# Softmax sums of an attention kernel: GpSimd's share of the adds cut from a half to a quarter, with a third accumulator, and the last broadcast copied by ScalarE

## The diff under test

A third accumulator `accg` is GpSimd's alone. GpSimd now takes the chunks j with j mod 4 = 3; VectorE takes the other three of four, in two accumulators. The first chunk that reaches an accumulator is copied into it, as before. The sums over partitions take three accumulators, six products in place of four. The copy of the spread reciprocal from PSUM to `z` moves from VectorE to ScalarE.

```diff
+    accg = sbt("accg", [128, 1024], F32)
...
-                    aeng = "vector" if sp == 0 else "gpsimd"
-                    actr = sDVE if sp == 0 else sPL
+                    if j % 4 == 3:
+                        aeng, actr, ab, abuf = "gpsimd", sPL, 2, accg[:, :]
+                    elif j % 4 == 1:
+                        aeng, actr, ab, abuf = "vector", sDVE, 1, acc[:, 1024:2048]
+                    else:
+                        aeng, actr, ab, abuf = "vector", sDVE, 0, acc[:, 0:1024]
                     W(aeng, sACT, act_e)
...
-                    if j < 2:
-                        acc_last[j] = OP(aeng, actr, "tensor_copy",
-                                         acc[:, sp * 1024:(sp + 1) * 1024], eb)
+                    if not acc_init[ab]:
+                        acc_init[ab] = True
+                        acc_last[ab] = OP(aeng, actr, "tensor_copy", abuf, eb)
                     else:
-                        acc_last[sp] = OP(aeng, actr, "tensor_add",
-                                          acc[:, sp * 1024:(sp + 1) * 1024],
-                                          acc[:, sp * 1024:(sp + 1) * 1024], eb)
...
+                        acc_last[ab] = OP(aeng, actr, "tensor_add", abuf, abuf, eb)
...
                     MM(tail, onec[:, :],
                        acc[:, 1024 + half * 512:1024 + (half + 1) * 512],
+                       start=False, stop=False)
+                    MM(tail, onec[:, :], accg[:, half * 512:(half + 1) * 512],
                        start=False, stop=True)
...
-                W("vector", sPE, pe_bc)
-                rbc_val = OP("vector", sDVE, "tensor_copy", z[:, 0:1024],
-                             PA[:, 3072:4096])
-                tail_free_dve = rbc_val
+                W("scalar", sPE, pe_bc)
+                tail_free_act = OP("scalar", sACT, "copy", z[:, 0:1024],
+                                   PA[:, 3072:4096])
+                tail_free_dve = dve_recip
                 W("vector", sPE, pe_ctx_last)
-                W("vector", sDVE, rbc_val)
+                W("vector", sACT, tail_free_act)
```

More of the change, by code:

```diff
@@ L273, in build_nc @@
     tail_free_dve = 0
-    acc_guard = [0, 0]
+    tail_free_act = 0
+    acc_guard = [(None, 0), (None, 0), (None, 0)]
     pe_sums_prev = 0
@@ L337, in phase_p2 @@
     def phase_p2(g):
-        nonlocal ctx_evac_done, tail_free_dve, pe_sums_prev
+        nonlocal ctx_evac_done, tail_free_dve, tail_free_act, pe_sums_prev
         W("scalar", sGZ, last_zg)
@@ L359, in phase_p2 @@
                 W("gpsimd", sPE, pe_sums_prev)
-                acc_last = [0, 0]
+                acc_last = [0, 0, 0]
+                acc_init = [False, False, False]
                 def emit_scores(j):
@@ L387, in phase_p2 @@
                     spsum_free[sp] = act_e
-                    aeng = "vector" if sp == 0 else "gpsimd"
-                    actr = sDVE if sp == 0 else sPL
-                    W(aeng, sACT, act_e)
-                    W(aeng, actr, acc_guard[sp])
-                    if j < 2:
-                        acc_last[j] = OP(aeng, actr, "tensor_copy",
-                                         acc[:, sp * 1024:(sp + 1) * 1024], eb)
-                    else:
-                        acc_last[sp] = OP(aeng, actr, "tensor_add",
-                                          acc[:, sp * 1024:(sp + 1) * 1024],
-                                          acc[:, sp * 1024:(sp + 1) * 1024], eb)
-                    acc_guard[sp] = acc_last[sp]
-                    ebuf_free_acc[eslot] = (actr, acc_last[sp])
+                    if j % 4 == 3:
[4 more added lines that the diff above has]
+                        aeng, actr, ab, abuf = "vector", sDVE, 0, acc[:, 0:1024]
+                    W(aeng, sACT, act_e)
+                    gct, gvv = acc_guard[ab]
+                    if gct is not None:
+                        W(aeng, gct, gvv)
+                    if not acc_init[ab]:
+                        acc_init[ab] = True
+                        acc_last[ab] = OP(aeng, actr, "tensor_copy", abuf, eb)
+                    else:
+                        acc_last[ab] = OP(aeng, actr, "tensor_add", abuf, abuf, eb)
+                    acc_guard[ab] = (actr, acc_last[ab])
+                    ebuf_free_acc[eslot] = (actr, acc_last[ab])
                     vchunk = kvw[:, base + 4096 + j * 128:base + 4096 + (j + 1) * 128]
@@ L410, in phase_p2 @@
                 pe_ctx_last = sPE.v
-                W("tensor", sDVE, acc_last[0])
-                W("tensor", sPL, acc_last[1])
+                W("tensor", sDVE, max(acc_last[0], acc_last[1]))
+                W("tensor", sPL, acc_last[2])
                 W("tensor", sDVE, tail_free_dve)
+                W("tensor", sACT, tail_free_act)
                 for half in range(2):
```

## What the kernel has to compute

```python
q = rope(x @ Wq.T)                      # 32 heads of 128
K = k_cache[block_table]; V = v_cache[block_table]   # 8 kv heads, 4096 keys
attn = softmax(q @ K.T / sqrt(128))     # 4 query heads share a kv head
ctx = attn @ V
x = layernorm(x + ctx @ Wo.T)
x = layernorm(x + x @ w)                # w: int8 kernel of 512 rows, repeated 8 times
```

## The kernel as it stood

| | before |
|---|---|
| three timed runs | 10086.94, 10392.23, 10471.39 us |
| the profiled execution | 10081.02 us, span 10079.5 us |
| TensorE busy (matmul) | 5608.0 us (56%) |
| VectorE busy | 3894.2 us (39%) |
| GpSimd busy | 2817.8 us (28%) |
| ScalarE busy | 2336.1 us (23%) |
| chain that ended last | PE 36%, POOL 26%, DMA 9%, DVE 9% |
| granted TensorE clock, every core | 0.873 of full speed |

### One profiled run, no edit

One profiled execution on the slowest core, in us unless ns is written; L12 is line 12 of the kernel. 1 busy time (PEld: TensorE's weight loads), 2 busy tenths in 40 slices (PEclk: granted clock), 3 DMA queues, 4 the chain that ended last, 5 costly groups with the idle time before them and its releaser, 6 DMA issues.

```text
span 10079.5 us, 70431 instructions; the slowest of 8 cores (10025.3 to 10079.5 us)
## 1 busy us (share of the span) xinstructions
PE 5608.0 (56%) x25472; PEld 2444.8 (24%) x25472; DVE 3894.2 (39%) x2224; ACT 2336.1 (23%) x2216; POOL 2817.8 (28%) x1064
## 2 busy tenths in 40 slices
PE   0000028666603567666765766667476666837778
PEld 0000013111102522111362211127131111713333
DVE  0000003667610225776522466761246766121222
ACT  0000001545400003554300354540024554000000
POOL 0000001666510003666500366650026666000000
PEclk9999999888856789888887988889798888968889
DMA  9999763000067332001034200103420010342221
GB/s 110 123 151 133 165 144 109 17 13 13 9 147 178 139 131 67 9 17 34 26 142 131 71 17 17 34 9 138 140 84 17 17 34 1 131 128 67 84 73 70
DMA packets 820117, 791.05 MB, mean 78 GB/s; under 512 B 706625, under 2 KB 772162, under 8 KB 777282
## 3 DMA queue, kind: packets, MB, share of 16 engines
q1 hardware_dynamic: 813570, 664.90, 22.2%
q0 software_dynamic: 6208, 121.64, 9.5%
HBM read 583.05 MB, written 260.05 MB: 84 GB/s over the span
## 4 chain that ended last, share of the span: by engine, by line
PE 36%; POOL 26%; DMA 9%; DVE 9%; another core or an unknown queue 8%; SPq 7%; issue 3%; ACT 2%; POOLq 0%; ACTq 0%; DVEq 0%
PE PA L177 36%; POOL acc L170 26%; SPq L163 7%; DVE recip L170 4%; DVE z L170 3%; DMA wqT_s<-slab 2%; DMA woT_s<-slab 2%; DMA x1b_s<-z 1%; ACT ebuf L170 1%; DMA z<-x_in 1%; DVE attnb L170 1%; DVE xcar L170 1%; ACT qraw L170 1%; DMA slab<-vc_in,idx 1%
## 5 line engine op out<-in xcount | busy, mean ns | idle before, releaser
L170 POOL TENSOR_TENSOR acc<-acc,ebuf 128x1024 f32<-128x1024 f32 x960 | 2729.7, 2843 | 367.3 <-ACT ebuf L170 245.1
L170 ACT ACTIVATE ebuf<-PA,konst 128x1024 bf16<-128x1024 f32 x2048 | 2241.3, 1114 | 2100.8 <-PE PA L177 1477.4
L170 DVE TENSOR_TENSOR acc<-acc,ebuf 128x1024 f32<-128x1024 f32 x960 | 2463.6, 2566 | 581.4 <-ACT ebuf L170 581.4
L177 PE MATMUL PA<-xcar,slab 128*128 128x512 bf16 x4096 | 916.1, 382 | 1980.8 <-DMA slab<-wqT_s 1980.8
L177 PE MATMUL PA<-ebuf,kvw 128*128 128x512 bf16 x4096 | 1294.9, 399 | 918.5 <-ACT ebuf L170 810.8
L177 PE MATMUL PA<-qTar,kvw 128*128 128x512 bf16 x4096 | 1332.8, 413 | 10.1 <-DVE qTar L170 10.1
L177 PE MATMUL PA<-slab,xcar 128*128 128x256 bf16 x8192 | 903.7, 274 | 391.4 <-DMA slab<-woT_s 382.5
L177 PE MATMUL PA<-kvw,xcar 128*128 128x512 bf16 x4096 | 893.6, 382 | 374.4 <-DMA xcar<-x1b_s 374.4
L170 DVE TENSOR_TENSOR z<-PA,sing 128x512 f32<-128x512 f32 x128 | 88.5, 691 | 2420.9 <-PE PA L177 2420.9
L177 PEld LDWEIGHTS PA<-xcar,slab 128*128 128x128 bf16 x4096 | 402.6, 98 | 2450.5 <-issue 1996.5
L170 POOL CAST acc<-ebuf 128x1024 f32<-128x1024 bf16 x64 | 66.5, 1039 | 3294.8 <-ACT ebuf L170 3274.0
(11 more groups left out here) (31 smaller groups left out, 1045.6 us busy)
## 6 DMA issues: line engine op xcount, KB each, us to landing
slab<-wqT_s SPq DMA_DIRECT2D x128, 1024.0 KB, 4.9
slab<-woT_s SPq DMA_DIRECT2D x64, 2048.0 KB, 7.8
wq_s<-wq_in POOLq DMA_DIRECT2D x4, 8192.0 KB, 231.0
wo_s<-wo_in POOLq DMA_DIRECT2D x4, 8192.0 KB, 227.3
wqT_s<-slab SPq DMA_DIRECT2D x32, 1024.0 KB, 8.0
kvw<-vg_s SPq DMA_DIRECT2D x32, 1024.0 KB, 5.5
woT_s<-slab SPq DMA_DIRECT2D x32, 1024.0 KB, 7.1
z<-x_in SPq DMA_DIRECT2D x16, 2048.0 KB, 7.6
```

What stands on the lines that cost most here:

```text
L170: getattr(e, m)(*a, **kw2).then_inc(c.h, 1))
L177: e.matmul(o, l, r, start=st, stop=sp).then_inc(c.h, 1))
```

## Timing with the edit

New time over old: 0.9728, so faster.

| | before | after |
|---|---|---|
| ratio of the undisturbed times, 95% interval | 1 | 0.9728 [0.9705, 0.975] |
| median of ten timed runs each | 10142.68 us | 10039.49 us |
| lowest of ten | 10085.81 us | 9786.86 us |
| profiled execution (slowest core's span) | 10081.02 us (10079.5 us) | 9823.8 us (9822.3 us) |
| GpSimd busy | 2817.8 us | 1297.8 us |

The kernel became 2.7% faster. Part of the executions of both kernels ran at a lower clock, which is why the medians lie closer together than the ratio; applied to the 10087 us from which the forecast started, the ratio gives about 9,813 us.

What follows compares the result with a forecast made beforehand. The prediction took GpSimd's adds, 6.14 us per four chunks, to bound the attention stage. Saving 4.6 us on chunks and 0.1 us on the copy, less 2.65 us of sums, nets 2.0 us a pass: 9,960 us, range 9,830 to 10,250.

Steps and rivals of the forecast that it cites:

- What bounds the stage: GpSimd's adds, back to back: Attention stage: GpSimd's adds start every 3.07 us, 6.14 us for four chunks, while TensorE, ScalarE and VectorE wait.
- While GpSimd's add runs, VectorE gets about one add done.: Group of four chunks: one VectorE add during GpSimd's 2.9 us, two alone in 2.5 us, about 5.4 us.
- The forecast's second reason: Exponent buffer reused three chunks later: GpSimd add 2.9 us, two exponentials of about 1.1 us, with hand-overs about 5.4 us.
- The saving over the chunks: Chunk adds of a pass: 0.75 us a group over seven groups, less a first write become copy, about 4.6 us saved.
- The two added products in the sums: Column sums after the last add: six products instead of four take about 2.65 us more, wholly on the chain.
- The copy on ScalarE: Copy of the spread reciprocal: ScalarE's in place of VectorE's 1.24 us gains 0.1 us.
- The way to the other side, two of three VectorE adds at 2.77 us: Chunk adds: collisions make a group about 6.9 us, a pass 9 us longer, near 10,650 us; slower by over 2%: 0.11.
- The sum: Whole attention pass: net saving 2.0 us, times 64 passes, 130 us off 10,087 us.

## Afterwards

### Why the gain came, and why it was twice the forecast

**The main cause.** VectorE's and GpSimd's float32 adds run one after the other, not side by side, so what a group of four chunks costs is the sum of both engines' turns, and the change swaps a dear turn for a cheap one. A turn is counted from the end of the add that had its turn before. GpSimd's is 1.98 to 1.99 us of its 2.12 us; VectorE's is 1.08 us behind a GpSimd add and about 1.14 us behind one of its own. Before, four chunks held two of each: 2 x (1.99 + 1.08) = 6.14 us. After, one and three: 1.98 + 3.36 = 5.34 us, where 3.36 us is VectorE's run of three. That is 0.80 us a group; with the dearer column sums taken off, a pass (32 chunks, 64 passes in all) fell by 4.4 us, 282 us in all.

Two kernels show it. With all adds on VectorE alone, the chunks of a pass fell from 46.87 to 43.33 us (and the whole pass from 64.76 to 57.61 us, the rest in cheaper column sums), so GpSimd's help was worth less than nothing. With VectorE's adds cut to an eighth of their columns and GpSimd's half of the chunks kept as in the kernel before, GpSimd's adds fell from a median of 2.92 us to 2.12 us and a pass from 69.16 to 59.54 us: what set the pace was not how many adds GpSimd did, but that both engines' adds had to take turns.

**What bounds the stage: GpSimd's adds, back to back.** Right as the chain of waits showed it, but read one level too shallow. GpSimd was always inside an instruction, yet some 0.8 us of each 2.92 us was a wait that the profile counts as busy.

**"While GpSimd's add runs, VectorE gets about one add done."** This step failed as a mechanism. VectorE gets almost nothing done: in the kernel before, its add that started inside a GpSimd add ended 1.08 us after it. The number for a group came out nearly right (5.4 us forecast, 5.34 us measured) by luck, since two errors cancel: the forecast gave VectorE one add for nothing that takes a turn of 1.08 us, and charged GpSimd's add at 2.9 us, 0.9 us of which is the end of VectorE's run before it and so was counted twice.

The forecast's second reason was the loop over the three exponent buffers: a GpSimd add, then two exponentials that need its buffer, about 5.4 us. A loop through the buffers does stand in the chain of waits after: one GpSimd add, three exponentials, one run of products and one VectorE add make 10.67 us for eight chunks, or 5.34 us a group. But its two adds are there at their stretched lengths, 2.85 and 2.62 us, and each has begun 0.86 and 1.52 us before the other engine's add ends. So it is the turns that hold them and not a missing buffer. This is read from the trace; no run gave the buffers more room.

**The saving over the chunks: 4.6 us forecast, about 5.8 us measured.** From the copy to the column sums a pass fell by 6.07 us, 0.2 us of it the shorter copy. The forecast took 0.75 us a group over seven groups and then took something off because GpSimd's first write of a pass becomes a cheap copy; but it was a copy of 1.04 us in the kernel before as well, and the eighth group was not in the sum, so there was nothing to take off. The measured 6.14 - 5.34 = 0.80 us a group, over seven, makes 5.6 us.

**The two added products in the sums: 2.65 us forecast, 1.70 us measured.** Mis-sized. The forecast priced the added products at the mean of the four before, 5.30 / 4 = 1.32 us; measured, the two made the sums 1.70 us longer, 0.85 us each. That mean mixes two levels of the clock, and what six products take beyond four lies at the end, where the clock has risen. The column sums of one pass in windows of the trace (us of the window, its length, busy us and count of each engine, then granted clock, share and GB/s of DMA), first before, then after:

```profile
1760.56:1763.20 2.64, 2.64 (x4) 0.47 (x5) 0.00 (x0) 0.00 (x0) 0.00 (x0) 0.53 0.00 0
1763.20:1765.90 2.70, 2.65 (x5) 0.30 (x3) 0.00 (x0) 0.00 (x0) 0.00 (x0) 0.82 0.00 0
```

```profile
1766.78:1770.00 3.22, 3.22 (x5) 0.54 (x6) 0.00 (x0) 0.00 (x0) 0.00 (x0) 0.56 0.02 5
1770.00:1773.50 3.50, 3.48 (x9) 0.50 (x6) 0.00 (x0) 0.00 (x0) 0.00 (x0) 1.00 0.00 0
```

TensorE had idled for 3.24 us (before) and 2.45 us (after) while it waited for the last adds; the sums start close to the lower level, 1.2 GHz (granted clock 0.53 and 0.56), and after the change their second half runs wholly at 2.4 GHz (1.00).

**The copy on ScalarE: 0.1 us forecast, 0.25 us measured,** from pass lengths of 64.63 us with the copy on VectorE and 64.38 us with it on ScalarE. A small term either way.

**The way to the other side, two of three VectorE adds at 2.77 us,** did not occur: VectorE's median add is 1.21 us, and of the three of a group one is long (2.60 us). By the turns it could not have occurred for long: a long VectorE add is one that waits for a GpSimd add, and there is only one GpSimd add to a group.

**The sum.** Forecast 4.6 + 0.1 - 2.65 = about 2.0 us a pass, 130 us. Measured 5.85 + 0.2 - 1.70 = about 4.4 us a pass, 282 us. Two terms were each about 1 us off and both in the same direction; since the net was a small difference of larger terms, it was wrong by a factor of two.

**The third accumulator** looked like a pure cost. It is not: with one accumulator for VectorE's three chunks the sums were 1.96 us shorter, but the chunks 3.06 us longer (a pass of 65.86 against 64.76 us). Undisturbed, VectorE's adds into one accumulator started 1.33 us apart, those that alternate 1.13 us.

### What to carry to other kernels

Before work is split between VectorE and GpSimd, see in the timeline whether an instruction on one ends nearly its own full length after the other's end; then the two take turns, and the split costs the sum of both, so that the faster engine alone may win (43.33 us for the chunks of a pass here, against 46.87 us with a quarter and 52.94 us with half of them on GpSimd). A duration whose median lies well above its minimum can hold a wait, and an engine that looks fully busy may be waiting inside its instructions. Where products follow an idle stretch, price an added one by the clock at the place where it will stand, not by the mean of its neighbours.

### What was not expected of the hardware

- The turn-taking is nearly complete: when GpSimd's add started 0.02 us ahead of VectorE's, GpSimd's took 2.12 us as if alone and VectorE's 3.19 us; when VectorE's started 0.07 us ahead, it took 1.23 us and GpSimd's 3.13 us.
- With GpSimd's adds gone, VectorE's adds of all 32 chunks are no longer what the exponentials wait for: these follow each other at 2.43 us a pair and wait 0.32 us for TensorE.
- Column sums of the same four products took 3.59 us at a granted clock of 1.00, when TensorE had idled for 0.94 us before them, and 5.30 us when it had idled for 3.24 us and the clock was 0.53 in their first half.
